# Sheaf pass of a graph network: rotation products in one instruction, the parameters' inputs and products ahead of the sums on TensorE, one-hots two groups back and sums added four back

## The diff under test

- VectorE makes the products of the two rotations in one TENSOR_TENSOR of 512 columns instead of four of 128. `sides_taken` is signalled by the instruction that scales the second side, one step earlier.
- On TensorE the order in a visit becomes: hidden-layer inputs of group e, spreading of the destinations of e+1, parameters of e, sums of e-3. Before: spreading of e, parameters of e-1, sums of e-3, hidden-layer inputs of e. The parameters now wait for ScalarE to have copied the last ones (`par_copied`), and VectorE reads the copy, not PSUM.
- ScalarE makes the one-hot of group e-2 in visit e, not of e-1.
- VectorE adds the sums of group e-4 in visit e, not of e-3, early in its visit. The window starts of eight groups are loaded together at the head of each octet; `winI` has four spare entries in front and four behind.

```diff
@@ -123,7 +123,8 @@
                  for h in range(2)]
-        winI = sb("winI", [P, NG], I32)
+        SKEW = 4
+        winI = sb("winI", [P, NG + OCT], I32)
         acc = sb("acc", [P, NPAD])
@@ -718,12 +719,14 @@
+                def relative(e, first):
+                    held(sp, sp_turns, (rel_spread, e.nth(1)))
+                    rows_ = tab_rel[bass.ds(first, UT), :]
+                    sp.dma_start(relrow, rows_.rearrange("(o t) p -> o (t p)", o=1)).then_inc(rel_in, 16)
                 def hidden_inputs(e):
-                    held(sp, sp_turns, (rel_spread, e.nth(1)))
-                    rows_ = tab_rel[bass.ds(e.scaled(OCT * UT, e.c * UT), UT), :]
-                    sp.dma_start(relrow, rows_.rearrange("(o t) p -> o (t p)", o=1)).then_inc(rel_in, 16)
-                    start = sp.value_load(winI[0:1, bass.ds(e.index(), 1)], min_val=0, max_val=N - P)
+                    relative(e, e.scaled(OCT * UT, e.c * UT))
+                    start = sp.value_load(winI[0:1, bass.ds(e.nth(SKEW), 1)], min_val=0, max_val=N - P)
@@ -823,7 +826,7 @@
-                skewed_octets(sp, sheaf_inputs, lambda: None,
+                skewed_octets(sp, sheaf_inputs, lambda: relative(Group(0, NG), 0),
                               lambda s, j: load_xr(j, B) if s == 5 else None,
@@ -1128,7 +1131,7 @@
-                def step(hid, vec):
+                def step(hid, vec, row):
                     if hid:
@@ -1139,10 +1142,10 @@
                         copy(qp[:, :, :], ring[hid.r][:, :, C:C + 2 * H]).then_inc(qp_ready, 1)
-                    if vec:
-                        h = vec.h
-                        act.wait_ge(summed[h], vec.summed(SHEAF))
-                        ac.add(nc.scalar.activation(nrel[h][:, :], rel[:, vec.cols()], ACT.Copy, scale=-1.0))
+                    if row:
+                        h = row.h
+                        act.wait_ge(summed[h], row.summed(SHEAF))
+                        ac.add(nc.scalar.activation(nrel[h][:, :], rel[:, row.cols()], ACT.Copy, scale=-1.0))
                         ac.wait()
@@ -1173,8 +1176,12 @@
                 act.wait_ge(stored, stores(B, SHEAF, NCH))
-                skewed_octets(act, lambda e: step(e, e.before(1) if e.c else None),
-                              lambda: step(None, Group(0, NG - 1)), front, back,
+                def trail():
+                    step(None, Group(0, NG - 1), Group(0, NG - 2))
+                    step(None, None, Group(0, NG - 1))
+                skewed_octets(act, lambda e: step(e, e.before(1) if e.c else None, e.before(2) if e.c > 1 else None),
+                              trail, front, back,
                               lambda u, part: ac.enter(u, 3 * OCT), ac.leave)
@@ -1504,24 +1511,13 @@
-                def step(hid, vec, add):
-                    if hid:
-                        held(pe, pe_turns, (rel_in, hid.scaled(16 * OCT, 16 * (hid.c + 1))))
-                        for t in range(2):
-                            last = mm(psC[:, t * 512:(t + 1) * 512], onesB[:, :], relrow[:, t * 512:(t + 1) * 512])
-                        last.then_inc(rel_spread, 1)
-                    if vec:
-                        held(pe, pe_turns, (par_read, vec.nth(1 + NCH)))
-                        parameters(vec.nth(NCH + 1))
-                    if add:
-                        held(pe, pe_turns, (msg_ready[add.h], add.pairs(3)))
-                        held(pe, pe_turns, (added[1 - add.h], add.scaled(4, (add.c + 1) // 2 + 1 + NPAIR * SHEAF)))
-                        held(pe, pe_turns, (onehot_ready[add.h], add.pairs(1 + NPAIR * SHEAF)), (added[add.h], add.summed(SHEAF)))
-                        for n, lhs in enumerate((msg[add.h], rest4[add.h])):
-                            for u in range(UT):
-                                last = mm(sums[0][0:C, :], lhs[:, u, :], onehot[add.h][:, u, :], start=(n + u == 0),
-                                          stop=(n == 1 and u == UT - 1))
-                        last.then_inc(summed[add.h], 1)
+                def spread_rel(e):
+                    held(pe, pe_turns, (rel_in, e.scaled(16 * OCT, 16 * (e.c + 1))))
+                    for t in range(2):
+                        last = mm(psC[:, t * 512:(t + 1) * 512], onesB[:, :], relrow[:, t * 512:(t + 1) * 512])
+                    last.then_inc(rel_spread, 1)
+                def step(hid, add):
                     if hid:
@@ -1536,13 +1532,25 @@
                         last.then_inc(preT_ready, 1)
+                        spread_rel(hid.before(-1))
+                        held(pe, pe_turns, (par_copied, hid.nth(NCH)))
+                        parameters(hid.nth(NCH + 1))
+                    if add:
+                        held(pe, pe_turns, (msg_ready[add.h], add.pairs(3)))
+                        held(pe, pe_turns, (added[1 - add.h], add.scaled(4, (add.c + 1) // 2 + 1 + NPAIR * SHEAF)))
+                        held(pe, pe_turns, (onehot_ready[add.h], add.pairs(1 + NPAIR * SHEAF)), (added[add.h], add.summed(SHEAF)))
+                        for n, lhs in enumerate((msg[add.h], rest4[add.h])):
+                            for u in range(UT):
+                                last = mm(sums[0][0:C, :], lhs[:, u, :], onehot[add.h][:, u, :], start=(n + u == 0),
+                                          stop=(n == 1 and u == UT - 1))
+                        last.then_inc(summed[add.h], 1)
                 def trail():
-                    step(None, Group(0, NG - 1), Group(0, NG - 3))
-                    step(None, None, Group(0, NG - 2))
-                    step(None, None, Group(0, NG - 1))
-                skewed_octets(pe, lambda e: step(e, e.before(1) if e.c else None, e.before(3) if e.c > 2 else None), trail,
+                    for n in (3, 2, 1):
+                        step(None, Group(0, NG - n))
+                spread_rel(Group(0, 0))
+                skewed_octets(pe, lambda e: step(e, e.before(3) if e.c > 2 else None), trail,
                               lambda s, j: mix3(j, B) if s == 4 else None,
@@ -1586,6 +1594,7 @@
             v.memset(X[:, nfull:NB, :], 0.0).then_inc(padded, 1)
+            v.memset(winI[:, :], 0)
             v.memset(narrow[C:C + 1, :], 0.0).then_inc(cleared, 1)
@@ -1654,7 +1663,7 @@
                 ch.wait()
-                v.tensor_copy(winI[:, :], winF)
+                v.tensor_copy(winI[:, SKEW:SKEW + NG], winF)
                 tt(by_group(relF), by_group(dstF), along(winF, 2, UT), ALU.subtract).then_inc(rel_ready, 1)
@@ -1757,8 +1766,7 @@
                     tt(ve, sides[:, :, 0, :, :], along(scales[:, :, 0, :], 3, D), ALU.mult)
-                    ch.add(tt(ue, sides[:, :, 1, :, :], along(scales[:, :, 1, :], 3, D), ALU.mult))
-                    ms = ch.value()
+                    tt(ue, sides[:, :, 1, :, :], along(scales[:, :, 1, :], 3, D), ALU.mult).then_inc(sides_taken, 1)
                 if vec:
@@ -1766,11 +1774,9 @@
-                    dve.wait_ge(dve_chain, ms)
-                    tt(prod_[:, :, 0, :, :], along(ve[:, :, 0, :], 2, D), ue, ALU.mult).then_inc(sides_taken, 1)
-                    for a in range(1, D):
-                        last = tt(prod_[:, :, a, :, :], along(ve[:, :, a, :], 2, D), ue, ALU.mult)
-                    ch.add(last)
+                    dve.wait_ge(sides_taken, n + 2)
+                    ch.add(tt(prod_.rearrange("p t a b k -> p (t a) b k"), along(ve.rearrange("p t a k -> p (t a) k"), 2, D),
+                              along(ue.rearrange("p t b k -> p t (b k)"), 2, D), ALU.mult))
                     ms = ch.value()
@@ -1792,6 +1798,8 @@
                     vs = ch.value()
+                if adding:
+                    adding()
                 if mes:
@@ -1842,8 +1850,6 @@
                     vs = ch.value()
-                if adding:
-                    adding()
                 if vec:
@@ -1855,7 +1861,7 @@
-            VEC_CHAIN, MES_CHAIN, NORM_CHAIN = 10, 9, 6
+            VEC_CHAIN, MES_CHAIN, NORM_CHAIN = 10, 8, 6
             start = ch.n
@@ -2162,7 +2168,7 @@
                 def window_start(e):
-                    return dve.value_load(winI[0:1, bass.ds(e.index(), 1)], min_val=0, max_val=N - P)
+                    return dve.value_load(winI[0:1, bass.ds(e.nth(SKEW), 1)], min_val=0, max_val=N - P)
@@ -2235,9 +2241,15 @@
+                begins = []
+                def window_starts(e):
+                    _, begins[:] = nc.values_load_multi_w_load_instructions(winI[0:1, bass.ds(e.nth(0), OCT)],
+                                                                            engines=[dve.engine], min_val=0, max_val=N - P)
                 def step(vec, mes, add_):
                     def adding():
-                        add(SHEAF, add_, window_start(add_))
+                        add(SHEAF, add_, begins[(add_.c + SKEW) % OCT])
@@ -2245,15 +2257,22 @@
                           (mes.nth(NCH + 1), mes.h, ring[mes.r], msg[mes.h][:, :, :], msg_ready[mes.h]) if mes else None,
```

(14 more changed lines are left out.)

## The computation

```python
xi = xf[col]
xj = xf[row]
cat_ve = jnp.concatenate([xi, xj], axis=-1)
cat_ue = jnp.concatenate([xj, xi], axis=-1)
Fve = _householder(_mlp(cat_ve, mlp1_w, mlp1_b, mlp2_w, mlp2_b))
Fue = _householder(_mlp(cat_ue, mlp1_w, mlp1_b, mlp2_w, mlp2_b))
xjr = xj.reshape(-1, D, H)
msg = jnp.einsum('eka,ekb,ebh->eah', Fve, Fue, xjr)
msg = msg * (dis[col] * dis[row])[:, None, None]
agg = jax.ops.segment_sum(msg.reshape(-1, D * H), col, num_segments=n)
```

## Baseline

| | |
|---|---|
| time before, median of 3 runs | 10901.41 us (10897.48 to 10908.76) |
| the profiled execution: time, span | 10899.94 us, 10898.1 us |
| busy over the span: GpSimd, TensorE, its weight loads, VectorE, ScalarE | 71%, 56%, 47%, 42%, 19% |
| the sheaf pass, 5700 to 6700 us: GpSimd, TensorE, VectorE, ScalarE busy | 639, 742, 848, 659 us of 1,000 |
| granted clock of TensorE in that stretch | 0.80 (5300 to 5700 us: 0.80) |
| sheaf pass in the page's 40 slices of 272 us (where VectorE is busiest) | slices 17 to 24 |
| a visit without node work, one-hot to one-hot on ScalarE | 5603.34 to 5613.71 us |

### Profiler output for the unedited kernel

The page is one execution under the profiler, slowest core; times in us unless marked ns, Lnnn a source line. Parts: engine busy times, 40 slices in busy tenths (PEclk is TensorE's granted clock), DMA queues, the critical chain, the costliest instruction groups (busy, mean ns, idle before and its releaser), DMA issues.

```text
span 10898.1 us, 169011 instructions
## 1 busy us (share of the span) xinstructions
PE 6063.0 (56%) x33212; PEld 5077.9 (47%) x33212; DVE 4546.7 (42%) x11039; ACT 2102.0 (19%) x5704; POOL 7772.3 (71%) x8227
## 2 busy tenths in 40 slices
PE   3555555535555555877777775344444455555556
PEld 2444444434444544666666664333333333333334
DVE  4444444413333333888888885122222222222222
ACT  1000000000000001666666663000000001111111
POOL 4777777677777775766666665777777767777775
PEclk8666666656666665888888886555655556656655
DMA  4111111122222221211111111111111111111111
GB/s 53 30 32 30 31 31 31 29 53 59 60 59 60 59 60 42 43 41 41 41 41 41 41 41 29 29 29 29 29 30 29 29 30 34 35 34 34 34 35 38
DMA packets 600927, 424.95 MB, mean 39 GB/s; under 512 B 425325, under 2 KB 468401, under 8 KB 600193
## 3 DMA queue, kind: packets, MB, share of 16 engines
q0 software_dynamic: 262912, 350.68, 15.2%
q1 hardware_dynamic: 324273, 64.68, 3.1%
q10 hardware_dynamic: 13008, 3.28, 0.2%
HBM read 386.43 MB, written 31.54 MB: 38 GB/s over the span
## 4 chain that ended last, share of the span: by engine, by line
POOL 51%; issue 24%; DVE 10%; PE 9%; ACT 3%; DVEq 1%; DMA 1%; POOLq 0%; SPq 0%; ACTq 0%
POOL ringS L861 26%; POOL srcI L861 12%; POOL dstI L861 12%; PE psA L1211 7%; ACT onehot L1148 2%; PE psD L1211 1%; DVE prod L1575 1%; PE psB L1211 1%; DVEq L2165 1%; DVE psB L1575 1%; DVE onehot L1575 1%; DVE work L1575 1%; DVE vecs L1575 1%; DVE vecA L1575 1%; DVE psB L1753 1%
## 5 line engine op out<-in xcount | busy, mean ns | idle before, releaser
L861 POOL DMA_INDIRECT ringS<-tab_h,ixS x3328 | 3143.1, 944 | 1254.6 <-issue 1033.1
L1575 DVE TENSOR_TENSOR acc<-acc,psA 64x128 f32 (+2 forms) x1040 | 293.8, 282 | 4136.2 <-PE psA L1211 4020.5
L1211 PE MATMUL psA<-onehot,msg 128*64 128x128 f32 x6656 | 1425.2, 404 | 1056.0 <-DVE onehot L1575 733.9
L1211 PE MATMUL psA<-onehot,ringS 128*65 128x128 f32 (+2 forms) x4992 | 1114.0, 415 | 1586.8 <-DVE onehot L1575 858.3
L861 POOL DMA_INDIRECT srcI<-tab_h,ixS x1664 | 1571.7, 945 | 507.4 <-issue 506.8
L1211 PEld LDWEIGHTS psA<-onehot,msg 128*64 128x64 f32 x6656 | 1285.3, 216 | 1312.6 <-issue 1310.7
L861 POOL DMA_INDIRECT dstI<-tab_h,ixS x1560 | 1473.4, 944 | 475.7 <-issue 475.4
L1211 PEld LDWEIGHTS psA<-onehot,ringS 128*65 128x65 f32 (+2 forms) x4992 | 1023.0, 257 | 1655.1 <-issue 1655.0
L1575 DVE TENSOR_TENSOR onehot<-psD,rel 128x1024 f32<-128x1024 f32 x832 | 1015.2, 1220 | 249.9 <-issue 249.9
L861 POOL DMA_INDIRECT ringS<-tab_sheaf,ixS x832 | 791.7, 952 | 459.0 <-issue 238.8
L1211 PE MATMUL psA<-onehot,srcI 128*65 128x128 f32 (+2 forms) x2496 | 559.2, 417 | 766.1 <-DVE onehot L1575 538.7
(11 more groups left out here) (253 smaller groups left out, 8252.3 us busy)
## 6 DMA issues: line engine op xcount, KB each, us to landing
side<-tab_h SPq DMA_DIRECT2D x9984, 0.2 KB
ringS<-tab_h,ixS POOLq DMA_INDIRECT x3328
side<-tab_h SPq DMA_DIRECT2D x3328, 0.5 KB
srcI<-tab_h,ixS POOLq DMA_INDIRECT x1664
dstI<-tab_h,ixS POOLq DMA_INDIRECT x1560
ringS<-tab_sheaf,ixS POOLq DMA_INDIRECT x832
attr<-in_edge_attr SPq DMA_DIRECT2D x207, 64.0 KB
srcI<-tab_sheaf,ixS POOLq DMA_INDIRECT x416
```

The source lines that it names most:

```text
L861: pool.indirect_dma_start(slot, None, table[:, :], bass.IndirectOffsetOnAxis(ap=index, axis=0))\
L1211: return nc.tensor.matmul(out_, lhsT, rhs, start=start, stop=stop)
L1575: return v.tensor_tensor(out_, a, b, op)
```

## On the chip

New time over old: 1.0014, so close to no change.

| | before | after |
|---|---|---|
| median | 10899.03 us (10893.73 to 10908.76, 20 runs) | 10914.39 us (10909.41 to 10925.42, 20 runs) |
| ratio after/before, 95% interval | | 1.0014 (1.0008 to 1.0021) |
| the profiled execution: time, span | 10899.94, 10898.1 us | 10913.75, 10911.9 us |
| sheaf pass, from VectorE's first product for `rest4` to its last | 2313.8 us | 2325.9 us |

What follows compares the result with a forecast made beforehand. VectorE, nearly back to back, was taken to bound the sheaf pass, just above GpSimd's gathers; 7.1 us less in each of 23 octets, 163 us, plus three lesser octets gave about 170, less 15 for jitter: 10745 us, range 10680 to 10820.

Steps and rivals of the forecast that it cites:

- The single product: VectorE, sheaf pass: four rotation products, 0.88 us a group, become one of 0.69 us, 0.18 us less a group.
- The loads together: VectorE, sheaf pass: the 0.52 us load gap before each group's sum goes, against one 1.5 us batch an octet.
- The wait for parameters goes: VectorE, sheaf pass: its wait for parameters, 0.38 us a group, vanishes because TensorE makes them ahead of its sums.
- The ring through TensorE: TensorE's sums over ScalarE's one-hot, hidden layer and parameters back to sums: 9.8 us, next limit, just under 10.
- The strongest way to the other side: TensorE: sums behind parameters, all 32 matmuls at 219 ns, 7.0 us; 60 us more, 10960 us; slower: 0.06.

## Looking back

### Why the prediction was wrong

The prediction named 10745 us (10680 to 10820), 1.4% faster; the kernel took 10914.39 us, 0.14% slower. Its sum was 7.1 us less per octet of eight groups: 1.4 for the product, 4.2 for the window loads less 1.5 for loading them together, and 3.0 for the wait for parameters. The octet came out 1.0 us longer, 91.4 us in place of 90.4 (all averages here are over 14 whole octets late in the sheaf pass). The main cause is two costs that the sum left out or priced too low: the eight window loads in a lump at the octet's head (worth 0.55% of the kernel when undone alone) and ScalarE standing in line for a transpose behind the reordered sums (0.46% when undone alone; 0.75% for the pair). About half of the miss is these two; the rest is mostly a new wait of VectorE for the sums, whose cause is in part open.

**The single product: right.** 1.4 us an octet were forecast; the octet without VectorE's waits and load gaps fell from 80.2 to 78.8 us, and put into the kernel before alone this edit gives 10888.32 us, ratio 0.9972.

**The loads together: mis-sized, and the wrong baseline.** Loading eight starts at once was priced at 1.5 us an octet. It takes 2.9: the idle time at the octet's head went from 38.4 to 78.9 us in 14 octets. The first of VectorE's records there, in one octet of after (us from the start of the last instruction of the octet before, duration, operation):

```
 0.09 0.063 COMPARE_BRANCH
 2.86 0.085 FUSED_REGOPS
 2.98 0.602 TENSOR_LOAD <-winI
 3.62 0.19  FUSED_REGOPS
 3.84 0.029 SEQ_ASSERT
 3.91 0.19  FUSED_REGOPS
 4.13 0.023 SEQ_ASSERT
```

One load of 0.60 us, and then 0.28 us for each of the eight values; before, a single load took 0.30 us, 0.19 for its register work, and cost 0.57 us of gap with the rest. So the batch saves the load, and not the work on each value. And the other half of the same change, the addition moved to an early place in the visit, had made the single loads cheap already: with single loads at the new place their gap is 26.8 us in 14 octets, 1.9 an octet, where it was 63.4 us. Against that, loading together is a loss, and with the loads put back to one before each addition the changed kernel took 10871.07 us, ratio 0.9959 in place of 1.0014.

**The wait for parameters goes: this step failed.** The prediction took 3.0 us an octet off because TensorE makes the parameters ahead of its sums, as if they were then simply there. VectorE's waits for other engines' results of the group work rose from 3.0 to 7.0 us an octet (42.1 us for parameters in 14 octets; then 43.7 for parameters and 54.0 for sums). The parameters did move ahead, but only TensorE's order was looked at. ScalarE also works in a fixed order, and after the parameters of a group it has two things that wait for other engines, ahead of the next group's one-hot for the hidden layer and its copy `qp`, without which TensorE can't begin that group. One is the copy of a transpose that TensorE does behind the sums, once an octet: now that the parameters come before the sums, ScalarE reaches it 5 us of matmuls too early and stands 67.6 us in 14 octets. With this copy alone put one group later the changed kernel took 10881.49 us, ratio 0.9968, and the wait for parameters fell from 43.7 to 6.0 us in 14 octets.

The other is the square root of the norms, for which ScalarE waits 175.5 us in 14 octets until VectorE ends its visit. From there a chain leads back to VectorE. In one visit of after: VectorE's reduction ends at 5683.00, square root 5683.04, one-hot for the hidden layer from 5683.20, `qp` 5685.29, TensorE's inputs 5685.96 (after 2.87 us of idle time), hidden layer 5688.17, parameters 5688.68, sums 5690.34 to about 5696.0, VectorE's addition 5696.18. VectorE's own work between its reduction and its addition took 12.2 us, the chain to the end of the sums 13.0, and VectorE waited 0.94. In another visit, which TensorE began without idle time, the chain took 11.6 us (5534.59 to about 5546.2) with sums of 3.7 us in place of 5.7, and the addition at 5547.31 waited for nothing. The mean shows the same: the 32 sum products of a group took 5.7 us in the 71 visits that TensorE began after more than 1 us of idle time, and 4.5 us in the 34 that it began with none. So the 3.9 us an octet for sums arise where the chain is longer than VectorE's own way. That last step is argued from the trace; no run moved the square root.

**With both undone** (single loads, and the copy one group later) the kernel took 10850.62 us, ratio 0.9939 (0.9922 to 0.9955): 0.75 of the 1.55 points between forecast and result are these two. Of the octet's distance to the forecast 83 us, 8.4 us, they explain 3.9. What is left is mostly the 3.7 us wait for sums; the single loads, 1.6 us of gap and some 0.5 of work, are 0.6 over what the forecast gave the batch. The square root isn't the only candidate behind that wait: with both undone ScalarE's `qp` copy waited 119.9 us in 14 octets for the landing of GpSimd's gathers (43.9 in the changed kernel, 12.6 in the one before), and the gathers in turn wait for VectorE's messages, 99.3 us. No run separates the two.

**VectorE's parts don't add to the rest's.** In the old order the product alone gives 0.9972 and the loads together 0.9994, but both give 10942.78 us, ratio 1.0023, with the wait for parameters at 7.2 us an octet in place of 3.0. VectorE's visits there alternate, 8.8 and 11.8 to 12.1 us, and so they do in the kernel before, with 9.6 to 9.9 and 10.9 to 11.6 in the mean. The three pairs of visits without node work take 21.0 us each before, 20.7 with the product alone, 20.4 with the loads together alone and 20.7 with both: in the pairs the two parts gain no more than the product alone, the rest of VectorE's saving is waited away. In that order sums, one-hot, hidden layer, parameters and VectorE's visit form a loop over two groups (in the chain of waits of before sums follow sums by 20.6 us), which fits. Why the loads alone get a shorter pair stays open. The longer way through the octet's head is paid in full, and with both it is longer still: a gap of 6.7 us, where the loads together alone have 5.7. That 1.0 us, a third of the 2.9 us by which this octet (92.16) exceeds that with the product alone (89.25), isn't the loads but the branch in front of them, of which more in the last section.

**The ring through TensorE: right in size, but not the whole ring.** The prediction counted 9.8 us from TensorE's sums over ScalarE back to the sums and set it just under GpSimd's 10. Two visits that TensorE ran through without idle time at their start took 9.67 and 9.78 us (inputs at 5618.24, 5627.91 and 5637.69). But TensorE stood 173.5 us in 14 octets, 12.4 an octet, before the inputs, waiting for ScalarE's `qp`: a wait that this count had at nothing.

**The strongest way to the other side was not it.** It had all 32 sum matmuls at the slow clock, 60 us slower in all. The sums became a little quicker: of the 32 of a group, the first 16 took 375 ns each in the mean instead of 395, the second 16 were as before (308 and 305), and the two halves' busy times add up to 5.4 us a group instead of 5.6, where this rival had 7.0. What slowed down is the work right behind TensorE's new waits: the four parameter products 366 ns instead of 284, the inputs' transposes 361 instead of 326. TensorE's granted clock in these octets was 0.78, not 0.80, and its busy time rose from 68.0 to 71.4 us an octet. So the rival had a cost of the right kind in the wrong place; these products lie on the chain to the sums, and what they cost the kernel no run shows. What TensorE did in after, mean ns of a matmul and its idle time before:

```profile
L1218 PE MATMUL psA<-onehot,msg 128*64 128x128 f32 x1792 | 348.1, 375 | 33.5 <-DVE acc L1583 33.1
...
L1218 PE MATMUL psD<-ident,qp 128*128 128x128 f32 x448 | 123.2, 361 | 0.0
L1218 PE MATMUL psD<-w2bd,hreT 128*128 128x48 f32 x448 | 101.8, 366 | 0.0
L1218 PE MATMUL psD<-shared,pqwin 128*32 128x128 bf16 x2688 | 88.6, 234 | 174.5 <-ACT qp L915 173.5
```

### What to carry to other kernels

A reordering on one engine has to be followed through every in-order engine that feeds it: ask of each instruction there that waits what stands behind it, above all of rare ones such as one transpose an octet. Moving one such copy a single group later was worth 0.46% here. Before work is batched, look at what a single piece costs in its new place; loads that hide behind other instructions are cheaper than a quicker lump at the one place where the engine is late already. And a saving on an engine that is "nearly back to back" is only worth its size if the loop through the other engines is shorter too: measure the parts alone and together, since they need not add.

### What was unexpected of the hardware

- Eight window starts read in one instruction: 0.60 us for the load, then 0.28 us a value (0.19 of register work and a check), against 0.30 us for a single load with the same 0.19 behind it.
- From the branch back to an octet's head to VectorE's next record pass 2.8 us in the mean (in the records above, from 0.09 to 2.86), about 0.3 of them behind the last instruction. With VectorE's two edits alone in the old order the branch starts only at that instruction's end, and the next record follows 3.5 to 3.8 us later. The Trainium skill, page "Runtime: NRT & Kernel Launch", section "Instruction fetch mechanics", says that a taken branch to a target outside the current window has to fetch its page before execution goes on. The traces agree: a DMA packet of 8,192 bytes on the profile's instruction queue starts 1.0 to 1.3 us behind each of these branches and takes 0.3 to 0.6 us; in the kernel with the two edits alone there are two, at 0.6 to 0.9 and 1.0 to 1.2 us, and the second takes 0.7 to 0.9 us. What fills the time from the packet's end to the next record isn't shown.
- A 512-column product of VectorE takes 0.68 us where four of 128 columns take 0.88 together, and as the only edit it moved a kernel of 10918 us by 30 us.
- TensorE's long wait moved from in front of the sums (179.4 us in 81 waits) to in front of the hidden layer's inputs (173.5 us in 77). The small products behind it became up to 29% slower (366 against 284 ns), the first 16 sum products quicker by 5%, and the granted clock fell from 0.80 to 0.78, though all its waits together fell from 315 to 279 us in 14 octets.
